# Moving the key and value projections of the second cross attention into the first routing stage, with DRAM between

## The chip, the cores and the metric

The kernel runs on one core of a Trainium2 chip. The metric is device time in microseconds (us) of one execution, the median of several. Engines: TensorE (PE, with its weight loads PEld), VectorE (DVE), ScalarE (ACT), GpSimd (POOL), and SyncE (SP), which only issues DMAs here.

## What is computed

Four residual layers over 64 samples of 128 tokens with 128 features, and a context of 77 tokens per sample:

```python
x = x + xattn0(layernorm(x), ctx)      # 16 heads of 8, keys and values from ctx
x = x + ffn0(layernorm(x))             # latent attention, then 4 experts, one per token
x = x + xattn1(layernorm(x), ctx)      # 8 heads of 64; k = ctx @ Wk, v = ctx @ Wv
x = x + ffn1(layernorm(x))             # 8 experts, two per token
```

The keys and values of the third layer depend on the context and on weights alone, not on x.

## The kernel before

Tokens stay in SBUF; 4 samples make a group, so there are NG = 16 groups of TG = 512 tokens. Every matrix is held as an fp16 high part and an fp16 low part, and `product` (lines 130 to 136) makes one product of three matmuls (high by high, high by low, low by high). Engines run straight lists of instructions and meet only at semaphores; each engine's list is in program order.

Five stages follow one another: the first cross attention (to about 380 us of the span), the latent attention (to 841 us), the first experts (`mixture`, to 1092 us), the second cross attention (`wide_attention`, to about 1520 us) and the second experts (`experts`).

**The routing part of `mixture`** (841 to 959 us) walks over the 16 groups. For group g, PE turns the normed rows of group g+1 (`turn`) and multiplies group g by the gate (`score`); after an even group it also ranks the pair before (`rank`). ACT copies the turned rows to fp16 (`split`) and sums squares for group g+2 (`squares`). DVE norms the rows of group g+1 (`norm`), makes the low part (`split`), and then, in odd groups, picks the expert of each of 1024 tokens (`pick`), in even groups turns ranks into row numbers (`stand`). POOL makes the inverse roots for group g+2 (`roots`) and sends the rows of a pair of groups to their places in DRAM by 8 indirect DMAs, four per group (`send`). After the last `stand`, SP loads the first tile of sorted rows once all sends have landed (line 2472), and the experts begin.

**The wide stage** runs 64 steps, one per sample b of group g, as a software pipeline. Per step PE does: `scores` (24 short matmuls, after the exponentials of the step before are done), in some steps transposes for later groups (`turn_rows`, `route.turn`), one quarter of the queries of group g+1 (`project("q")`), the output projection of step -3, `values` of step -2, one quarter of the keys of group g+1 (`project("k")`, line 1454, three matmuls of 308 columns), the values of this sample (`project_values`, line 1472, three matmuls of 512 columns), and the transposes of the weights of step -1 (`turn_weights`). ACT copies query parts (line 1595), takes the eight exponentials (line 1613), copies key parts (line 1597), attention outputs (line 1626), the values (line 1606) and the turned weights (line 1621). DVE takes the maxima (line 1710), low parts of queries (1699), keys (1702) and outputs (1719), the residual, and the norms and routing work for the second experts. POOL divides the weights by their sums (`share`, line 1837), splits the second experts' weights, adds the first experts' results (line 1866), makes roots, and from group 4 on sends rows for the second experts (`route.send`, line 1216, 8 per group). Queries and keys share one PSUM bank, pP; values, turned rows and the routing's turned rows share another, pR. SP fetches, per group, the experts' results of group g+4 (line 1889) and a piece of late weights (line 1900).

Functions that are quoted below: `product`, and of `mixture` and `wide_attention` what the change touches.

Of the kernel before, what the change touches and what calls it, by code (L numbers as in the profile page):

```python
# [33 lines left out]
Q_SCALE = -0.125  # L34
LN_EPS, RMS_EPS = 1e-5, 1e-6
# [1320 lines left out]
def wide_attention(nc, c, X, late, late_hi, late_lo, route, tables):  # L1356
# [4 lines left out]
    HB = WH_ // 2  # L1361
    with ExitStack() as ctx:
# [22 lines left out]
        Kh, Kl = sb("Kh", [P, 2, HB, GB * KC], F16), sb("Kl", [P, 2, HB, GB * KC], F16)  # L1385
        V = sb("V", [P, GB, WH_, WD], F32)
# [13 lines left out]
        v_ready, v_kept = sem("v_ready"), sem("v_kept")  # L1400
# [7 lines left out]
        def use(g, what, b=0):  # L1408

            if is_first(g):  # L1410
                return b + HB * int(what == "q")
            return lin(g, 2 * GB, 2 * b + int(what == "k"))
# [33 lines left out]
        def _(pe):  # L1446

            def project(what, g, b):
                wait(pe, evac, use(g, what, b))
                if what == "q":  # L1450
                    pe.wait_ge(x_lo, lin(g, 1, 1))
                    mm = product(pe, pP[:, :TG], W.of("w_q", b * P, P), (xh[:, g[1] % 2, :], xl[:, g[1] % 2, :]))
                else:
                    mm = product(pe, pP[:, :GB * KC], W.of("w_k", b * P, P), W.of("ctx", lin(g, GB * KC), GB * KC))
                mm.then_inc(used, 1)
# [7 lines left out]
            def project_values(g, b, nxt2):  # L1463
                wait(pe, v_kept, lin(g, GB, b))
                scored = routed(g)[1]
                if b == 0 and is_first(g):
                    pe.wait_ge(x_lo, 2)
                elif b == 1 and scored:
                    pe.wait_ge(route.lo_made, lin(scored, 1, 1))
                elif b == GB - 1 and nxt2:  # L1470
                    pe.wait_ge(x_lo, lin(g, 1, 3))
                product(pe, pR[:KC, :], W.of("ctx", lin(g, GB * KC, b * KC), KC),
                        W.of("w_v", 0, WHID)).then_inc(v_ready, 1)

            def scores(g, p, b):
                wait(pe, exp_done, lin(g, GB, b))
                if b == 0:
                    pe.wait_ge(evac, lin(g, 2 * HB, 2 * HB))
                q, k_ = slice(b * P, (b + 1) * P), slice(b * KC, (b + 1) * KC)
                for k in range(HB):  # L1480
                    for n, (left, right) in enumerate(((Qh, Kh), (Ql, Kh), (Qh, Kl))):
                        for o in range(2):
                            half = slice(WD * o, WD * (o + 1))
                            mm = pe.matmul(pS[:, o, k, :KC], left[half, p, k, q], right[half, p, k, k_],
                                           start=k == 0 and n == 0, stop=k == HB - 1 and n == 2,
                                           skip_group_check=True)
# [9 lines left out]
            def values(g, b):  # L1496
                pe.wait_ge(w_kept, lin(g, GB, b + 1))
                wait(pe, ol_done, lin(g, GB, b))
                for k in range(HB):
                    for o in range(2):  # L1500
                        half = slice(WD * o, WD * (o + 1))
                        mm = pe.matmul(pO[half, k, :], V[:KC, b, 2 * k + o, :], PT[:KC, b % 2, HB * o + k, :],
# [39 lines left out]
            def step(g, p, b, nxt, nxt2):  # L1542
# [3 lines left out]
                if b == GB - 1 and nxt2:  # L1546
                    pe.wait_ge(v_kept, lin(g, GB, b))
                    settle(pe, c)
                    turn_rows(shift(g, 2))
                if b == 1 and scored:  # L1550
                    pe.wait_ge(v_kept, lin(g, GB, b))
                    settle(pe, c)
                    route.turn(pe, scored, pR, 0)
                if nxt:
                    project("q", shift(g, 1), b)
# [12 lines left out]
            def finish():  # L1568
# [8 lines left out]
                pe.wait_ge(v_kept, NB)  # L1577
# [13 lines left out]
        def _(act):  # L1591
            def part(what, g, p, b):
                act.wait_ge(used, use(g, what, b) + 1)
                if what == "q":
                    act.activation(Qh[:, p, b, :], pP[:, :TG], ACT.Copy, scale=Q_SCALE).then_inc(hi_made, 1)
                else:
                    act.activation(Kh[:, p, b, :], pP[:, :GB * KC], ACT.Copy).then_inc(hi_made, 1)
# [4 lines left out]

            def keep_values(g, b):
                act.wait_ge(v_ready, lin(g, GB, b + 1))
                wait(act, pv_ready, lin(g, GB, b - GB + 1))
                act.activation(V[:KC, b].rearrange("k h d -> k (h d)"), pR[:KC, :], ACT.Copy).then_inc(v_kept, 1)

# [20 lines left out]
            def begin():  # L1628
                for b in range(HB):
                    part("k", (None, 0), 0, b)  # L1630
                    if b == 1:
                        rows_hi((None, 0))
                for b in range(HB):
                    part("q", (None, 0), 0, b)
                rows_hi((None, 1))

            def step(g, p, b, nxt, nxt2):
# [6 lines left out]
                if nxt:  # L1644
                    part("q", shift(g, 1), 1 - p, b)
                exps(g, b)
                if nxt:
# [1255 lines left out]
```

## Time and profile before

| | |
|---|---|
| median of 3 runs | 1819.71 us (1818.80 to 1823.86) |
| the profiled execution, span | 1818.3 us |
| PE busy | 1468.8 us (81%) |
| DVE busy | 1324.1 us (73%) |
| ACT busy | 1168.5 us (64%) |
| POOL busy | 790.0 us (43%) |

The span runs from the first to the last instruction. Busy shares are averages over stages that are limited by different engines, so the rows below are taken by stage. PE's granted clock is 1.00 at 2.4 GHz and 0.50 at 1.2 GHz.

### The profile page before, as it was taken

Reading aid. Unit: us, or ns where it says so; the run is one execution under the profiler, and the core shown is the slowest. Engines: PE = TensorE matmul, PEld = TensorE weight load, DVE = VectorE, ACT = ScalarE, POOL = GpSimd, SP = SyncE. Lnnn points to the kernel's source line nnn. Section 1 sums busy time; section 2 is a strip of 40 time slices with the busy share of each in tenths; the row PEclk is TensorE's granted clock in tenths of the full one; section 3 lists DMA queues with packets and bytes.
Section 4 is the critical chain, followed back from the end, with each engine's and each line's share of the span. In section 5 each row is a group of like instructions: output and inputs, shape, how many; then the busy total and the mean of one; then the engine's idle time right before and its main releaser. Section 6 shows DMA issues by size and latency. Waiting matters only on the chain. (4 is left out here: it accounts for less than half of the span.)

```text
span 1818.3 us, 61954 instructions
## 1 busy us (share of the span) xinstructions
PE 1468.8 (81%) x22193; PEld 1100.7 (61%) x22194; DVE 1324.1 (73%) x3697; ACT 1168.5 (64%) x2992; POOL 790.0 (43%) x836
## 2 busy tenths in 40 slices
PE   3999999937999999995217985999999986799990
PEld 2666666625666666664216872777767765677880
DVE  4887888748999999975544655788888885566665
ACT  2766666723565556555317984999999983577770
POOL 1000000022333333322873562448778777766660
PEclk9999999958999999997558996999999996899995
DMA  3222122000110011000112222001111112232228
GB/s 93 63 60 62 58 72 61 27 9 28 37 37 26 31 37 37 25 32 11 42 60 71 75 59 57 25 14 49 46 49 37 37 34 64 86 100 87 74 69 278
DMA packets 120153, 100.94 MB, mean 56 GB/s; under 512 B 18387, under 2 KB 111318, under 8 KB 119920
## 3 DMA queue, kind: packets, MB, share of 16 engines
q1 hardware_dynamic: 98000, 67.75, 12.9%
q0 software_dynamic: 12928, 25.60, 4.0%
q10 hardware_dynamic: 8992, 4.47, 0.8%
q8 instruction: 149, 2.44, 0.6%
q14 instruction: 84, 0.69, 0.1%
HBM read 43.44 MB, written 32.96 MB: 42 GB/s over the span
## 5 line engine op out<-in xcount | busy, mean ns | idle before, releaser
L2658 POOL DMA_INDIRECT e_back<-e_out_rows,e_G x142 | 147.2, 1037 | 77.2 <-issue 51.7
L1613 ACT ACTIVATE w_weights<-w_pS,w_ng 128x77 f32<-128x77 f32 x512 | 158.9, 359 | 21.7 <-DVE w_ng L1710 21.7
L581 ACT ACTIVATE m_PT<-m_pS 128x1024 f32<-128x1024 f32 x128 | 130.5, 1020 | 60.3 <-PE m_pS L451 58.5
L581 ACT ACTIVATE a_PT<-a_pS 77x1024 f32<-77x1024 f32 x128 | 130.6, 1020 | 48.1 <-PE a_pS L451 47.2
L732 DVE TENSOR_REDUCE m_mx<-m_pM 128x8 f32<-128x1024 f32 x128 | 155.6, 1216 | 6.3 <-PE m_pM L422 5.1
L1216 POOL DMA_INDIRECT e_rows<-re_R,re_index x128 | 130.0, 1016 | 55.3 <-issue 48.1
L2679 DVE TENSOR_TENSOR e_gl<-e_g,e_gh 128x512 f16<-128x512 f32 x142 | 98.3, 692 | 58.9 <-ACT e_g L2634 53.7
L854 POOL TENSOR_SCALAR a_var<-a_aggr 128x4 f32<-128x4 f32 x16 | 3.1, 194 | 290.3 <-DVE a_aggr L656 290.3
L1613 ACT ACTIVATION_READ_ACCUMULATOR w_weights<-w_pS,w_ng 128x1 f32 x512 | 122.1, 241 | 0.0
L2631 ACT ACTIVATE e_gh<-e_pU 128x512 f16<-128x512 f32 x142 | 84.9, 598 | 47.5 <-PE e_pU L136 47.5
L134 PE MATMUL e_pL<-YW,e_gh 128*128 x568 | 110.4, 222 | 1.7 <-DVE e_gl L2679 1.4
L1837 POOL TENSOR_TENSOR w_weights<-w_weights,w_rec 128x616 f32<-128x616 f32 x64 | 78.2, 1221 | 74.4 <-DVE w_rec L1715 74.0
L135 PE MATMUL e_pL<-YW,e_gh 128*128 x568 | 105.1, 223 | 0.1
L136 PE MATMUL e_pL<-YW,e_gl 128*128 x568 | 104.1, 221 | 0.0
L732 DVE TENSOR_REDUCE a_mx<-a_pM 128x8 f32<-128x616 f32 x128 | 101.1, 789 | 0.5 <-PE a_pM L422 0.5
L2262 POOL DMA_INDIRECT e_back<-e_out_rows,e_G x70 | 71.8, 1026 | 63.8 <-DVE e_out_rows L2413 49.5
L2401 DVE TENSOR_TENSOR e_gl<-e_g,e_gh 128x512 f16<-128x512 f32 x70 | 49.4, 706 | 48.4 <-ACT e_g L2197 46.0
L2634 ACT ACTIVATE e_g<-e_pU 128x512 f32<-128x512 f32 x142 | 84.1, 592 | 0.0
L134 PE MATMUL e_pU<-e_TH,YW 128*128 128x256 f16 x284 | 79.0, 278 | 1.5 <-DVE e_TL L2671 1.0
L136 PE MATMUL e_pU<-e_TH,YW 128*128 128x256 f16 x284 | 78.9, 278 | 0.0
L135 PE MATMUL e_pU<-e_TL,YW 128*128 128x256 f16 x284 | 78.9, 278 | 0.0
L2237 POOL DMA_INDIRECT e_rows<-e_R,e_index x64 | 63.1, 986 | 22.2 <-issue 17.7
(402 smaller groups left out, 5636.0 us busy)
## 6 DMA issues: line engine op xcount, KB each, us to landing
e_G<-e_rows SPq DMA_DIRECT2D x106, 132.0 KB, 2.3
e_B<-e_back SPq DMA_DIRECT2D x16, 512.0 KB, 6.9
X<-in_x SPq DMA_DIRECT2D x16, 256.0 KB, 3.3
Qs<-a_qh SPq DMA_DIRECT2D x64, 64.0 KB, 2.3
Qs<-m_qh SPq DMA_DIRECT2D x64, 64.0 KB, 2.1
Ks<-m_kh SPq DMA_DIRECT2D x32, 128.0 KB, 2.1
YW<-e_back SPq DMA_DIRECT2D x16, 256.0 KB, 3.1
w_stage<-in_late SPq DMA_DIRECT2D x16, 256.0 KB, 2.8
```

What stands on the lines that cost most here:

```text
L134: pe.matmul(out, lh, rh, start=first, stop=False, **kw)
L135: pe.matmul(out, lh, rl, start=False, stop=False, **kw)
L136: return pe.matmul(out, ll, rh, start=False, stop=last, **kw)
L581: act.activation(PT[:NK, b % 2, 8 * half:8 * half + 8, :], pS[:NK, :, :], ACT.Exp, scale=float(1.0 / np.sqrt(HD))).then_inc(exp_done, 1)
L732: dve.tensor_reduce(out=mx[:, 8 * half:8 * half + 8], in_=pM[:, :, :NK], op=ALU.max, axis=AX.X).then_inc(m_max, 1)
L1216: pool.indirect_dma_start(out=self.rows_dram, out_offset=bass.IndirectOffsetOnAxis(ap=self.index[:, q, b, r:r + 1], axis=0), in_=self.R[:, ...
L1613: ac = act.activation(weights[:, b % 2, n, :], pS[:, n // HB, n % HB, :KC], ACT.Exp, bias=ng[:, b % 2, n:n + 1], scale=-1.0, accum_out=sum ...
L1837: pool.tensor_tensor(weights[:, b % 2], weights[:, b % 2], rec[:, b % 2].rearrange("p (h o) -> p h o", o=1).to_broadcast([P, WH_, KC]), AL ...
L2631: act.activation(gh[:, u], pU[:, u], ACT.Gelu).then_inc(hi, 1)
L2634: act.activation(g32[:, half], pU[:, u], ACT.Gelu).then_inc(full, 1)
L2658: pool.indirect_dma_start(out=back, out_offset=bass.IndirectOffsetOnAxis(ap=G[:, r, s, D:D + 1].bitcast(I32), axis=0), in_=out_rows[:, r, ...
L2679: dve.tensor_tensor(gl[:, u], g32[:, half], gh[:, u], ALU.subtract).then_inc(lo, 1)
```

## The change

The 64 key projections and 64 value projections leave the wide stage, with the copies that ACT and DVE make of them. They are made in the routing part of `mixture`, group by group: four key products after `turn(g+1)` and ahead of `score(g)`, four value products after `score(g)` (and `rank`), in four PSUM banks that the experts use later. ACT copies the keys' high parts before `squares` and the values after it; DVE subtracts the keys' low parts at the end of its group, after `pick` or `stand`. SP writes each group's keys (128 x 4928 bytes) and values (77 x 8192 bytes) to DRAM from two staging buffers each, and waits for all of these writes before it goes on. In the wide stage SP fetches the keys and values of group g+1 during group g, after the fetches it had; `scores` and `values` wait for them in the first sample of a group. Keys have two buffers as before, values now two instead of one, where the context lay. The opening of the wide stage is put in another order, and waits on the copies of the values become waits on the parts that use the same bank.

The core of the diff:

```diff
@@ wide_attention
             def scores(g, p, b):
                 wait(pe, exp_done, lin(g, GB, b))
                 if b == 0:
-                    pe.wait_ge(evac, lin(g, 2 * HB, 2 * HB))
+                    pe.wait_ge(evac, lin(g, HB, HB))
+                    pe.wait_ge(k_in[p], 16 * (g[1] // 2 + 1))
...
             def values(g, b):
                 pe.wait_ge(w_kept, lin(g, GB, b + 1))
                 wait(pe, ol_done, lin(g, GB, b))
+                if b == 0:
+                    pe.wait_ge(v_in[g[1] % 2], 16 * (g[1] // 2 + 1))
...
             def begin():
-                for b in range(HB):
-                    project("k", (None, 0), b)
-                    if b == 1:
-                        turn_rows((None, 0))
-                for b in range(HB):
-                    project("q", (None, 0), b)
-                pe.wait_ge(x_lo, 1)
+                turn_rows((None, 0))
+                project((None, 0), 0)
                 turn_rows((None, 1))
+                for b in range(1, HB):
+                    project((None, 0), b)
...
                 if two:
                     values(*two)
-                if nxt:
-                    project("k", shift(g, 1), b)
-                project_values(g, b, nxt2)
                 if one:
                     turn_weights(*one)
...
                 exps(g, b)
-                if nxt:
-                    part("k", shift(g, 1), 1 - p, b)
                 if two:
                     output_hi(*two)
-                keep_values(g, b)
...
                 invert(g, b)
-                if nxt:
-                    part("k", shift(g, 1), 1 - p, b)
...
                 sp.dma_start(stage[:], late[:, bass.ds(lin(g, CL), CL)]).then_inc(late_loaded, 16)
+                if nxt:
+                    wait(sp, s_ready, lin(g, GB, 0))
+                    load_keys(g[1] + 1)
+                    wait(sp, pv_ready, lin(g, GB, 0))
+                    load_values(g[1] + 1)
...
             for g in range(4):
                 fetch((None, g))
+            load_keys(0)
+            load_values(0)
             route.bring(sp)
             tables.bring(sp)
@@ mixture, PE
+            def keys_ahead(g):
+                for k in range(HB):
+                    wait(pe, value_kept, GB * (g - 1) + k + 1)
+                    product(pe, pA[:, k, :GB * KC], W.of("w_k", k * P, P),
+                            W.of("ctx", g * GB * KC, GB * KC)).then_inc(ahead_made, 1)
+
+            def values_ahead(g):
+                for b in range(GB):
+                    pe.wait_ge(key_lo, HB * g + b + 1)
+                    product(pe, pA[:KC, b, :], W.of("ctx", (g * GB + b) * KC, KC),
+                            W.of("w_v", 0, WHID)).then_inc(ahead_made, 1)
...
                 if g + 1 < NG:
                     turn(g + 1)
+                keys_ahead(g)
                 score(g)
                 if g % GS == 0 and g:
                     rank(g // GS - 1)
+                values_ahead(g)
@@ mixture, ACT
             for g in range(NG):
                 split(g)
+                keys_ahead(g)
                 if not second and g + 2 < NG:
                     squares(g + 2)
+                values_ahead(g)
@@ mixture, DVE
+            def keys_ahead(g):
+                for k in range(HB):
+                    cols = slice(k * GB * KC, (k + 1) * GB * KC)
+                    dve.wait_ge(key_hi, HB * g + k + 1)
+                    dve.tensor_tensor(key_stage[:, g % 2, 1, cols], pA[:, k, :GB * KC], key_stage[:, g % 2, 0, cols],
+                                      ALU.subtract).then_inc(key_lo, 1)
...
                 if g % GS == GS - 1:
...
                     pick(g // GS)
                 elif g:
                     stand(g // GS - 1)
+                keys_ahead(g)
@@ mixture, SP
+            for g in range(NG):
+                sp.wait_ge(key_lo, HB * (g + 1))
+                sp.dma_start(c["keys"][g], key_stage[:, g % 2].rearrange("p l k -> p (l k)")).then_inc(keys_sent[g % 2], 16)
+                sp.wait_ge(value_kept, GB * (g + 1))
+                sp.dma_start(c["values"][g], value_stage[g % 2][:KC]).then_inc(values_sent[g % 2], 16)
+            for k in range(2):
+                sp.wait_ge(keys_sent[k], 16 * (NG // 2))
+                sp.wait_ge(values_sent[k], 16 * (NG // 2))
             sp.wait_ge(table, 1)
```

In `mixture`, ACT's `keys_ahead` copies the four key products to the high half of the staging buffer (after the write of group g-2 has landed) and its `values_ahead` copies the four value products to theirs, each as fast as PE makes them.

## Rows read from the trace of the kernel before

**Rows 1.** By stage, busy us: stretch, PE, PEld, DVE, ACT, POOL; clock, DMA.

```profile
846.00:940.00 94.00, 29.26 (x453) 22.50 (x452) 53.01 (x202) 31.93 (x128) 68.35 (x80) 0.50 0.11 37
1118.00:1226.00 108.00, 96.93 (x1337) 73.00 (x1338) 82.97 (x238) 99.71 (x400) 46.82 (x47) 0.99 0.08 22
1226.00:1512.00 286.00, 260.58 (x3593) 200.70 (x3591) 232.39 (x722) 253.88 (x982) 228.62 (x228) 0.98 0.14 42
```

**Rows 2.** Timeline of POOL in routing: a group's first send, and the next group's.

```profile
879.64 1.06 POOL L2237 DMA_INDIRECT e_rows<-e_R,e_index  x1 [0.20 <-issue]
...
886.09 1.06 POOL L2237 DMA_INDIRECT e_rows<-e_R,e_index  x1 [0.20 <-issue]
```

**Rows 3.** Timeline of routing: turn, scores, ranks, first tile load.

```profile
848.53 0.19 PE L134 MATMUL e_pL<-SH,e_XH 128*128 128x4 f16 x1
...
880.78 1.11 PE L2039 MATMUL e_pX<-ident,e_R 128*128 128x128 f32 x4 [4.73 <-DVE e_R L2290]
881.80 0.19 PE L134 MATMUL e_pL<-SH,e_XH 128*128 128x4 f16 x1
...
883.64 0.17 DVE L2356 CAST e_index<-e_slots 128x8 int32<-128x8 f32 x1
...
936.08 0.19 PE L134 MATMUL e_pL<-SH,e_XH 128*128 128x4 f16 x1 [1.79 <-DVE e_XL L2299]
...
938.60 0.19 DVE L2337 TENSOR_REDUCE e_group_sum<-e_either 128x4 f32<-128x32 f16 x1
...
958.73 3.29 SPq L2472 DMA_DIRECT2D e_G<-e_rows  x5
```

**Rows 4.** Timeline of POOL, wide stage, over two groups: its waits.

```profile
1276.10 1.01 POOL L1216 DMA_INDIRECT e_rows<-re_R,re_index  x1 [3.28 <-issue]
...
1313.93 1.22 POOL L1837 TENSOR_TENSOR w_weights<-w_weights,w_rec 128x616 f32<-128x616 f32 x1 [2.00 <-DVE w_rec L1715]
...
1325.24 1.01 POOL L1216 DMA_INDIRECT e_rows<-re_R,re_index  x1 [3.24 <-issue]
```

**Rows 5.** Timeline of ACT, wide stage: start and length of three copies.

```profile
1128.80 0.47 ACT L1597 ACTIVATE w_Kh<-w_pP 128x308 f16<-128x308 f32 x1
1129.10 0.62 ACT L1606 ACTIVATE w_V<-w_pR 77x512 f32<-77x512 f32 x1
1129.58 1.05 ACT L1621 ACTIVATE w_PT<-w_pW 77x1024 f32<-77x1024 f32 x1
```

**Rows 6.** Timeline of PE, wide stage, granted clock 1.00: key, value products.

```profile
1303.19 0.30 PE L134 MATMUL w_pP<-SH 128*128 128x308 f16 x1
...
1303.60 0.38 PE L134 MATMUL w_pR<-SH 128*77 128x512 f16 x1
```

**Rows 7.** Timeline of PE, wide stage, after a pause, at half clock.

```profile
1310.79 0.44 PE L134 MATMUL w_pP<-SH 128*128 128x308 f16 x1 [2.11 <-DVE w_Ql L1699]
...
1311.53 0.63 PE L134 MATMUL w_pR<-SH 128*77 128x512 f16 x1
1311.96 0.63 PE L135 MATMUL w_pR<-SL,SH 128*77 128x512 f16 x1
```

**Rows 8.** Groups by line, DVE, wide stage: the low halves of the keys.

```profile
L1702 DVE TENSOR_TENSOR w_Kl<-w_pP,w_Kh 128x308 f16<-128x308 f32 x60 | 27.9, 465 | 3.5
```

**Rows 9.** Busy time by 6 us slices around two such pauses.

```profile
1308.00:1314.00 6.00, 3.89 (x26) 2.73 (x21) 5.79 (x25) 3.73 (x19) 3.50 (x5) 0.72 0.07 24
...
1356.00:1362.00 6.00, 3.89 (x45) 2.99 (x42) 5.90 (x19) 3.18 (x18) 4.58 (x5) 1.00 0.07 23
```

**Rows 10.** The page's DMA issues: KB each, us to landing.

```profile
e_B<-e_back SPq DMA_DIRECT2D x16, 512.0 KB, 6.9
```

**Rows 11.** One line (DVE): ns shortest, median, longest, first and last start.

```profile
L1108 DVE SCALAR_TENSOR_TENSOR re_R<-X,re_aggr,re_rstd x64: 337/344/2591, 1162.4 to 1513.9; 128x128 f32<-128x128 f32 x64
```

**Rows 12.** Timeline of DVE and POOL, wide stage: four norms beside a share.

```profile
1305.99 3.44 DVE L1108 SCALAR_TENSOR_TENSOR re_R<-X,re_aggr,re_rstd 128x128 f32<-128x128 f32 x4
...
1307.19 1.23 POOL L1837 TENSOR_TENSOR w_weights<-w_weights,w_rec 128x616 f32<-128x616 f32 x1
```

More of the change, by code:

```diff
@@ L34 @@
 Q_SCALE = -0.125
+HB = WH_ // 2
+WK = HB * GB * KC
 LN_EPS, RMS_EPS = 1e-5, 1e-6
@@ L1399, in wide_attention @@
         x_turned, x_hi, x_lo = sem("x_turned"), sem("x_hi"), sem("x_lo")
-        v_ready, v_kept = sem("v_ready"), sem("v_kept")
+        k_in, v_in = [sem(f"k_in{k}") for k in range(2)], [sem(f"v_in{k}") for k in range(2)]
         s_ready, neg, exp_done = sem("s_ready"), sem("neg"), sem("exp_done")
@@ L1446, in _, with project @@
         def _(pe):
[L1448 to L1455, printed above, removed]
+            def project(g, b):
+                wait(pe, evac, use(g, b))
+                pe.wait_ge(x_lo, lin(g, 1, 1))
+                product(pe, pP[:, :TG], W.of("w_q", b * P, P),
+                        (xh[:, g[1] % 2, :], xl[:, g[1] % 2, :])).then_inc(used, 1)
             def turn_rows(g):
@@ L1591, in _, with part @@
         def _(act):
[L1592 to L1597, printed above, removed]
+            def part(g, p, b):
+                act.wait_ge(used, use(g, b) + 1)
+                act.activation(Qh[:, p, b, :], pP[:, :TG], ACT.Copy, scale=Q_SCALE).then_inc(hi_made, 1)
             def rows_hi(g):
@@ L1628, in begin @@
             def begin():
[L1629 to L1634, printed above, removed]
+                rows_hi((None, 0))
+                part((None, 0), 0, 0)
                 rows_hi((None, 1))
+                for b in range(1, HB):
+                    part((None, 0), 0, b)
             def step(g, p, b, nxt, nxt2):
@@ L1755, in step @@
                 if nxt:
-                    part("q", shift(g, 1), 1 - p, b)
+                    part(shift(g, 1), 1 - p, b)
                 if three:
@@ L1974, in mixture @@
         sent = [sem(f"sent{k}") for k in range(KEEP)]
+        ahead_made, key_hi, key_lo, value_kept = sem("ahead_made"), sem("key_hi"), sem("key_lo"), sem("value_kept")
+        keys_sent, values_sent = [sem(f"keys_sent{k}") for k in range(2)], [sem(f"values_sent{k}") for k in range(2)]
         brought = sem("brought")
@@ L2154, in split, with values_ahead @@
                 act.activation(XH[:, g % 2, :], pX[:, g % 2, :], ACT.Copy, **scale).then_inc(hi_made, 1)
+            def keys_ahead(g):
+                for k in range(HB):
+                    act.wait_ge(ahead_made, 2 * GB * g + k + 1)
+                    if k == 0:
+                        wait(act, keys_sent[g % 2], 16 * (g // 2))
+                    act.activation(key_stage[:, g % 2, 0, k * GB * KC:(k + 1) * GB * KC], pA[:, k, :GB * KC],
+                                   ACT.Copy).then_inc(key_hi, 1)
+            def values_ahead(g):
+                for b in range(GB):
+                    act.wait_ge(ahead_made, 2 * GB * g + HB + b + 1)
+                    if b == 0:
+                        wait(act, values_sent[g % 2], 16 * (g // 2))
+                    act.activation(value_stage[g % 2][:KC, b * WHID:(b + 1) * WHID], pA[:KC, b, :],
+                                   ACT.Copy).then_inc(value_kept, 1)
             if not second:
@@ L2766, in build @@
             c[f"{tag}_back"] = nc.dram_tensor(f"{tag}_back", (NB * P * choices, D), F32, kind="Internal").ap()
+        c["keys"] = nc.dram_tensor("w_keys", (NG, P, 2 * WK), F16, kind="Internal").ap()
+        c["values"] = nc.dram_tensor("w_values", (NG, KC, GB * WHID), F32, kind="Internal").ap()
         operands = ExitStack()
```

84 lines of the change are left out of this document (35 added, 49 removed).

## The prediction

> **What bounds the kernel now.** First the busy times by stage [rows 1]. In routing (the first stretch) POOL is the busiest engine, 68.35 of 94 us; PE has 29.26 us of work, and that at a granted clock of 0.50. POOL's timeline shows why it sets the pace: the first send of one group starts at 879.64, that of the next at 886.09 [rows 2], so a group costs 6.45 us there, four sends and a root. PE is ahead of it while places last: from the first score, 848.53, to the last, 936.08 [rows 3], are 15 intervals of 5.84 us, and the backlog is worked off between 936.08 and the first tile load at 958.73 [rows 3], a tail of 22.65 us. PE has room in time there, but its order is a chain: turn, score, and then the answer of DVE.
>
> In the first 108 us of the wide stage (groups 0 to 4 roughly, steps of 5.1 us) ACT is busy 99.71 us and PE 96.93; POOL has half the time free. In the later 286 us ACT is busy 253.88, PE 260.58, DVE 232.39 and POOL 228.62 [rows 1]: no engine is clearly ahead. There the question is who waits. POOL's timeline over two groups, 1276.10 to 1325.24, is 49.14 us (6.14 us a step), and its own waits in it that are not for its sends' own pace are the 2.00 us for DVE's reciprocals and the 3.24 us ahead of the next group's first send [rows 4], together 5.24 us. So from group 5 on POOL, with 43.9 us of work per pair of groups, stands close behind everything else.
>
> **Part 1, what leaves the wide stage.** ACT's copies of keys, values and weights start at 1128.80, 1129.10 and 1129.58 [rows 5]: a key copy costs 0.30 us of ACT and a value copy 0.48, 0.78 us a step. PE: at full clock the key product starts at 1303.19 and the value product at 1303.60 [rows 6], so 0.41 us; at half clock the first value matmul takes 0.43 us of PE, from 1311.53 to the next at 1311.96 [rows 7], so 0.215 at full and 0.645 for three; 1.05 us a step. DVE: 0.465 us for a low half [rows 8].
> Groups 0 to 4, some 20 steps: ACT loses 0.78 a step, 15.6 us at most; the rest of a step (exponentials after scores and maxima) is a chain that doesn't shrink, so I take 0.62 a step, -12.5 us.
> Groups 5 to 15, 5.5 pairs: POOL's work is unchanged, so the stage can lose at most its 5.24 us of waits per pair, 28.8 us. The other engines lose 0.5 to 1.05 us a step, 4 to 8 us a pair, about enough. POOL's waits for DVE's results will not all go; I take two thirds and a little more, -20 us.
> The beginning loses four key products (4 x 0.41) and their low halves (4 x 0.465), 3.5 us if all of it lay on the path; the norm of group 0 runs beside a part. I take -2.5 us, with ends -3.5 and +1 (the two new fetches may hold up others).
> Sum of the wide stage: -12.5 - 20 - 2.5 = -35 us; the ends are -15 (after group 4 nothing comes) and -48 (all that can go, 15.6 + 28.8 + 3.5).
>
> **Part 2, what routing gains.** PE's list per group becomes turn, four key products, score (and rank), four value products. The first value product waits for DVE's first low half, and DVE makes these only after `pick` or `stand`, which wait for the score or the rank. So PE has nothing to do from the score's start to the end of `stand` (881.80 to 883.64 and its 0.17, 2.01 us) or of `pick` (936.08 to 938.60 and 0.19, 2.71 us) [rows 3], and 0.48 us more for the first low half. DVE's norm of the next group, behind the wait, lies beside the value products. The chain of one group is turn + keys + (score to pick or stand) + low half + values + some 0.2 us of handing on.
> At full clock (turn 1.11 us at half [rows 3], so 0.56): 0.56 + 4 x 0.41 + 2.01 + 0.48 + 4 x 0.645 + 0.2 = 7.5 us for even groups, 8.2 for odd, mean 7.8.
> At half clock (key product 0.74 us, 1310.79 to 1311.53, value product 3 x 0.43 = 1.29 us [rows 7]): 1.11 + 2.96 + 2.01 + 0.48 + 5.16 + 0.2 = 11.9 us, odd 12.6, mean 12.3.
> Which clock? The stage ran at 0.50 with PE 31% busy [rows 1]; now PE will be about 68% busy, with one pause of 2.5 to 3 us in each group. The nearest pauses are those of the wide stage: PE idle 2.11 us ahead of 1310.79 [rows 7], after which the slice of 6 us shows 0.72; the slice at 1356, with a pause of the same kind, shows 1.00 [rows 9]. Of four such pauses that I read three lowered the clock and this one did not. A mean of 0.72 over 6 us is (1 - 0.72) x 6 / 0.5 = 3.4 us at half speed, that is some 1.6 us of PE work lost each time. With two thirds of the groups paying it: 7.8 + 1.0 = 8.8 us a group.
> POOL (6.45 us a group) is then no longer what paces it, and its backlog is gone. ACT adds four key and four value copies, 0.30 and 0.48 apart [rows 5], some 3.2 to 4.4 us, beside 31.93 us of 94 now [rows 1], which fits in 8.8.
> The sum: first score 3 us later for the key products before it, 851.5; 15 x 8.8 = 132, last score at 983.5, against 936.1. The tail: 2.7 for pick, 0.5 and some 4 for low halves and values ahead of the last rank, 1.4 for rank and stand, then the last pair's 8 sends at about 1.3 us, 10.4, and 2.4 to the load: 21.4 us, 1 us less than now. Routing: +47.4 - 1 = **+46 us**, with ends +30 (full clock) and +100 (half clock throughout).
>
> **Part 3, transfers and waits.** Per group SP writes 1.26 MB. At the best rate of a row, 37 GB/s at a share of 0.11 [rows 1], the engines would need some 3.7 us; at that of the fetched rows, 512 KB in 6.9 us [rows 10], 17 us. A staging buffer has two groups, 17.6 us, until ACT waits for it, and both writes run beside each other; so I take nothing, 17 us a group being the far end. SP's new waits in routing (low halves, values, and all writes landed) stand ahead of the fills and the first tile load; these wait anyway for the last 8 sends, over 10 us after the last values. If the last write outlived that cover, its excess of up to some 7 us would show. In the wide stage SP waits for the last scores and values of the group before, then fetches; behind it are the next results and late weights, needed more than a step later. A fetch has at least 5 steps, over 22 us, and needs 17 at the worst: nothing. PE's waits for them and for PSUM parts are then for things long done.
>
> **A stretch that speaks against it.** One norm of the second experts' rows takes DVE 344 ns in the median and 2591 at the longest [rows 11]; four of them, begun at 1305.99, took 3.44 us in place of 1.4, with POOL's share running from 1307.19 to 1308.42 inside them [rows 12]. The Trainium skill, page "SBUF — State Buffer", section "Who interferes with whom", has it that a DVE instruction with two SBUF inputs and a GpSimd instruction that reads SBUF shut each other out completely. The trace agrees, by the 3.44 in place of 1.4. By that rule a closer-packed POOL would hold up DVE more often, and the third rival below, at its time, would be likelier than I make it.
>
> **Result.** +46 - 35 = +11 us on the profiled 1818.3 us span, 1829.3; the median of the runs shown stands 1.4 us above that span, so about **1831 us**.
>
> **The rivals.**
> First, faster: the granted clock stays at 1.00, since the key and value products fill PE. Routing then costs its lower end, +30, and in the wide stage no stretch at half speed (3.4 us each, as above) is left to hold up what the lighter engines could do, so that it takes its whole end, -48: 1819.7 - 18 = 1802 us. For it: one pause of the four. Against it: the other three, and the longer pauses in routing. It decides from where fewer than one group in five loses clock: then the interval between scores is below 8.2 us.
> Second, slower: routing stays at half clock, 12.3 us a group: +100 - 35, 1885 us. For it: 0.50 in the whole stretch now. Against it: PE will be more than twice as busy.
> Third, slower: POOL takes the place of ACT from group 5 on; its waits remain, because DVE's norms stretch beside it [rows 11, 12] and make its inputs late again. Wide -15 only: 1819.7 + 31 = 1851 us. For it: POOL's 43.9 of 49.14 us [rows 4]. Against it: ACT and PE, busy 89 and 91% [rows 1], do make part of those waits.
> Fourth, the writes go at the slow rate, one after the other, 17 us a group, and ACT waits for its buffers: 15 x 17 = 255 instead of 132, 1955 us.
>
> **How the numbers follow.** Forecast 0.45, first rival 0.27, third 0.13, second 0.08, fourth 0.02, anything else 0.05. The forecast alone spans some 1815 to 1848 (8 to 10 us either way for the clock, as much for the wide stage). A range of 1798 to 1866 leaves out the second and fourth rival and the fringe of the others. A measurement of this kernel can tell about 0.3%, 5.5 us, from no change. Faster than that: the first rival and a tail of the forecast, 0.29; within it, 0.15, nearly all of it from the forecast; slower 0.56.
>
> **What would show it.** Routing: 8.8 us between scores (7.8: full clock, 12.3: half), the pause of 2.5 to 3 us on PE ahead of each group's first value product, a mixed granted clock, POOL with idle time, the first tile load 46 us later. Wide: steps of 5.1 us become 4.4 to 4.5 in groups 0 to 4, POOL's 5.24 us of waits a pair become under 2, PE never waits long for fetched keys or values. It is wrong if DVE's low halves don't hold up PE, if the clock goes to one level and stays, or if the steps after group 4 keep 6.1 us.

## The result and the profile after

The changed kernel takes 1843.69 us (median of 4 runs, 1834.61 to 1846.86) beside 1821.78 us for the kernel before (4 runs, one more than above): ratio 1.0117, 95% interval 1.0087 to 1.0147. The profiled execution has a span of 1832.3 us, 14.0 above the 1818.3 us of the one before. It was the shortest of the four, and the medians lie 21.9 us apart, so the account below holds for one execution; the scatter of 12 us was not traced further.

Where the 14.0 us come from (starts of the first tile load, of the first and the last maxima of the wide stage, and the span's end):

```
                                      before      after   difference
first tile load of the experts        958.73     990.51      +31.8
from there to the first maxima        161.94     158.53       -3.4
first to last maxima of wide stage    371.94     357.21      -14.7
from there to the end                 325.69     326.05       +0.4
```

Routing, the timeline of the changed kernel (start, length, instruction, idle time before it and what ended it), as in [rows 3]:

```profile
847.74 0.21 PE L136 MATMUL e_pL<-SH,e_XH 128*128 128x4 f16 x1
...
914.55 0.17 DVE L2368 CAST e_index<-e_slots 128x8 int32<-128x8 f32 x1
...
915.15 0.41 PE L136 MATMUL e_pU<-SH 128*77 128x512 f16 x1 [1.51 <-DVE e_key_stage L2444]
...
923.06 0.41 PE L136 MATMUL e_pU<-SH 128*77 128x512 f16 x1 [2.42 <-DVE e_key_stage L2444]
...
923.95 0.57 PE L137 MATMUL e_pU<-SL,SH 128*77 128x512 f16 x1
924.32 0.63 PE L138 MATMUL e_pU<-SH,SL 128*77 128x512 f16 x1
...
968.50 0.18 PE L136 MATMUL e_pL<-SH,e_XH 128*128 128x4 f16 x1 [0.47 <-DVE e_XL L2311]
...
990.51 4.74 SPq L2500 DMA_DIRECT2D e_G<-e_rows  x8
```

PE's pause ahead of the value products is there in nearly every group, ended by the keys' low half: 1.51 us behind `stand`, 2.42 behind `pick`. After the longer one the value matmuls slow down from 924 us on, and follow each other by 0.43 in place of 0.22 us. The 15 intervals between scores sum to 120.8 us, 8.05 on average: 7.2 us in groups with `stand`, 7.9 with `pick`, and more in the five in which the clock fell: 8.74 in one with `stand`, 9.4 to 9.6 in four with `pick`. The waits of PE between 850 and 966 us hold little else:

```profile
PE e_pU L136 <- DVE e_key_stage L2444: 27.6, 14, 2.5
PE e_pX L2019 <- DVE e_R L2302: 1.1, 1, 1.1
```

(total us, times, longest). Busy times by stretch (columns as in [rows 1]): routing of the changed kernel; then groups 0 to 4 and 5 to 14 of its wide stage:

```profile
846.00:969.00 123.00, 93.46 (x807) 58.83 (x805) 72.71 (x243) 86.08 (x251) 70.25 (x80) 0.92 0.50 180
...
1149.00:1259.00 110.00, 93.90 (x1305) 71.34 (x1304) 79.70 (x238) 93.46 (x388) 52.90 (x54) 0.89 0.27 78
1259.00:1489.00 230.00, 195.41 (x2887) 152.56 (x2886) 183.72 (x574) 196.13 (x789) 192.03 (x192) 0.94 0.32 97
```

The same groups in the kernel before:

```profile
1121.00:1235.00 114.00, 103.94 (x1429) 78.66 (x1430) 87.17 (x258) 107.24 (x428) 53.81 (x55) 1.00 0.09 26
1235.00:1476.00 241.00, 225.46 (x3117) 173.59 (x3114) 198.43 (x612) 223.25 (x869) 192.35 (x192) 0.98 0.13 41
```

ACT's busy time fell by 13.8 us in groups 0 to 4 and by 27 in 5 to 14, and PE's by 10 and 30, but the stretches shrank by 4 and 11 us only. POOL's work is the same. The waits of PE in the wide stage say what took over, before (1121 to 1493 us):

```profile
PE w_pP L134 <- DVE w_Ql L1699: 13.8, 10, 2.1
...
PE w_pW L1493 <- POOL w_weights L1837: 1.8, 5, 0.4
PE w_pS L1484 <- ACT w_weights L1613: 1.4, 2, 0.9
```

and after (1149 to 1506 us):

```profile
PE w_pW L1479 <- POOL w_weights L1797: 29.9, 27, 2.3
PE w_pS L1470 <- ACT w_weights L1587: 23.6, 23, 3.3
```

The key and value products had stood just ahead of the transposes of the weights. Without them PE stands still there until POOL's share or ACT's exponentials are done. From group 5 on POOL all but sets the pace where no norms are held up (see the table below). Its timeline over the two groups from 1297.74 to 1343.36, 45.62 us, has one longer wait left, 1.85 us ahead of the next group's first send; before, such a pair took 49.14 us with 5.24 us of these waits [rows 4]:

```profile
1297.74 1.01 POOL L1218 DMA_INDIRECT e_rows<-re_R,re_index  x1 [1.85 <-issue]
...
1343.36 1.00 POOL L1218 DMA_INDIRECT e_rows<-re_R,re_index  x1 [1.85 <-issue]
```

No wait for a fetched key or value is among PE's waits; a fetch of keys took 4.1 us (the page's DMA issues). After such pauses the clock falls; the first slice below lies in group 2, the others in groups 6 and 11:

```profile
1194.00:1200.00 6.00, 4.34 (x53) 3.53 (x55) 4.38 (x15) 6.00 (x27) 2.43 (x3) 0.76 0.01 3
...
1284.00:1290.00 6.00, 5.50 (x71) 4.25 (x72) 4.69 (x14) 4.77 (x17) 5.34 (x7) 0.72 0.08 23
1404.00:1410.00 6.00, 5.93 (x67) 4.66 (x69) 3.07 (x5) 3.87 (x14) 5.34 (x7) 0.72 0.08 25
```

Summed over slices of 2 us, as (1 - clock) / 0.5, PE was at half clock for 49 us from 1092 to 1520 us before, and for 104 us from 1120 to 1540 us after.

### The profile page after: what moved, and what is told of

Its sections match the earlier page's. It is cut to its first block and busy times, and to the rows that moved or that the text cites. A ratio compares the mean times of both kernels' runs of the same rounds, so it can differ in the third digit from the quotient of the medians.

```text
span 1832.3 us, 61912 instructions
## 1 busy us (share of the span) xinstructions
PE 1490.5 (81%) x22193; PEld 1109.0 (61%) x22194; DVE 1327.2 (72%) x3697; ACT 1181.3 (64%) x2992; POOL 795.6 (43%) x836
## 3 DMA queue, kind: packets, MB, share of 16 engines
q8 instruction: 148, 2.42, 0.6%
## 5 line engine op out<-in xcount | busy, mean ns | idle before, releaser
L2686 POOL DMA_INDIRECT e_back<-e_out_rows,e_G x142 | 151.8, 1069 | 71.3 <-issue 49.5
L1587 ACT ACTIVATION_READ_ACCUMULATOR w_weights<-w_pS,w_ng 128x1 f32 x512 | 113.4, 221 | 0.0
L1479 PE MATMUL w_pW<-ident,w_weights 128*77 128x128 f32 x512 | 75.5, 294 | 30.1 <-POOL w_weights L1797 30.1
L2274 POOL DMA_INDIRECT e_back<-e_out_rows,e_G x70 | 72.1, 1030 | 63.2 <-DVE e_out_rows L2425 49.2
L1479 PEld LDWEIGHTS w_pW<-ident,w_weights 128*77 128x77 f32 x512 | 60.2, 156 | 44.0 <-POOL w_weights L1797 38.2
L2413 DVE TENSOR_TENSOR e_gl<-e_g,e_gh 128x512 f16<-128x512 f32 x70 | 49.3, 704 | 47.9 <-ACT e_g L2209 45.4
```

The costliest lines, as they stand in the source:

```text
L1479: mm = pe.transpose(pW[:KC, h, :], weights[:, b % 2, h, :], c["ident"][:])
L1587: ac = act.activation(weights[:, b % 2, n, :], pS[:, n // HB, n % HB, :KC], ACT.Exp, bias=ng[:, b % 2, n:n + 1], scale=-1.0, accum_out=sum ...
L2686: pool.indirect_dma_start(out=back, out_offset=bass.IndirectOffsetOnAxis(ap=G[:, r, s, D:D + 1].bitcast(I32), axis=0), in_=out_rows[:, r, ...
```

## The experiments

Edits are shown against the changed kernel, and `...` stands for what is left out. The lengths of the wide stage's groups, from one group's first maxima to the next's (the last: to its last maxima), in the profiled executions; * marks a group near whose end four norms of the second experts' rows took 2.4 us or more from the first's start to the last's end (1.14 undisturbed), which is called held up below:

```
before         20.4 23.2  23.7  23.8  23.2  25.3* 23.8 25.3* 23.9 25.3* 23.2  25.2* 23.8 23.0  22.7 16.2
after          22.2 20.9  22.3  22.7  22.1  22.1  23.7 22.0  23.5 27.6* 22.0  26.0* 21.9 20.8  20.4 17.0
after_same     20.2 20.9  22.4  21.6  22.1  22.1  23.7 21.9  23.6 27.5* 22.0  26.0* 21.9 20.8  20.4 17.1
early_lows     20.2 20.9  21.5  22.5  20.9  25.9* 22.0 26.0* 21.9 26.0* 21.8  26.0* 23.3 20.8  20.4 17.1
fill_all       20.4 22.8  22.6  22.7  22.0  25.6* 23.6 25.5* 24.7 25.5* 23.5  25.6* 22.0 23.0* 21.6 16.5
fill_first     20.2 22.1  21.5  21.6  20.9  22.1  23.6 22.0  23.6 22.1  24.2  21.5  23.6 22.9* 21.5 17.1
values_only    21.3 22.0  22.5  22.4  22.0  25.7* 21.8 25.6* 21.9 25.6* 21.9  25.8* 21.9 23.3* 21.4 16.8
both_fill_add  20.1 23.2* 22.5* 22.6* 20.9  22.1  24.2 22.1  25.6 22.1  24.3  24.6* 22.9 23.4  20.3 17.1
```

**after_same: the changed kernel again.**

> The changed kernel once more, for a second trace and to compare the others with. Expected: 1.012 times the kernel before, as timed; first tile load of the first experts near 990 us, first to last maxima of the wide stage near 357 us, the granted clock at half for some 100 us between 1120 and 1540 us. If single drops of the clock are chance, their number and places differ between the two traces; if they follow from fixed pauses of TensorE, they are in the same places.

Measured: 1838.6 us, ratio 1.0121 (1.0086 to 1.0155); first tile load at 993.14, maxima 354.2 us apart, 94 us at half clock from 1090 to 1540 us. In routing six of the seven intervals with `pick` lasted over 9 us, not four, and none with `stand`; in the wide stage the single drops come in groups 2, 4, 6 and 8 to 12, as in the first trace, where group 3 had one too. The drops follow the pauses; only how many of routing's pauses end in one varies. Two differences between the traces give prices: group 3 took 22.7 us with a drop and 21.6 without one, and group 0 took 22.2 us in the first trace, where PE ran at half clock for a further 7 us from 1159 on, and 20.2 in the second. The norms are held up in the same two groups, 9 and 11, in both.

**route_only: routing makes, writes; nobody reads.** The wide stage is that of the kernel before.

```diff
-                    pe.wait_ge(k_in[p], 16 * (g[1] // 2 + 1))
...
+                if nxt:
+                    project("k", shift(g, 1), b)
+                project_values(g, b, nxt2)
...
-                    load_keys(g[1] + 1)
...
-                    load_values(g[1] + 1)
```

> The routing part of the change alone: keys and values are made and written to DRAM in routing, but the wide stage makes its own as in the kernel before and reads none of them. If the two parts add, routing costs what the trace of the changed kernel shows, +32 us (1.0175 times before), and the wide stage is as before: first to last maxima 372 us, five single drops of the clock. By the prediction's own number it would be +46 us (1.025). If routing's writes disturb what follows, the wide stage is longer than 374 us.

Measured: 1860.13 us, ratio 1.0214 (1.0197 to 1.0231), +39 us. First tile load at 992.80, +34.1; maxima 375.1 us apart (+3), last maxima to the end +3. Routing's cost is that of its own 15 intervals and not of the wide stage. Of the 6 us behind it, 2.6 are in group 0 (23.0 us beside 20.4), whose first 10 us ran at clock 0.50, where the kernel before had 1.00; the 3 us after the last maxima stay without a cause.

**wide_only: the wide part alone.**

```diff
-                keys_ahead(g)
+                if g == 0:
+                    keys_ahead(g)
...
-                sp.wait_ge(key_lo, HB * (g + 1))
-                sp.dma_start(c["keys"][g], key_stage[:, g % 2]...
+                sp.wait_ge(key_lo, HB)
+                sp.dma_start(c["keys"][g], key_stage[:, 0]...
```

> The wide part alone: routing makes keys and values of group 0 only, and these are written to DRAM for all 16 groups, so that the wide stage fetches as much as in the changed kernel (its keys and values after group 0 are those of group 0). If the parts add: routing +1 to +5 us, the wide stage 357 us from first to last maxima, and in all -15 us (0.992). By the prediction's number for the wide stage -35 us (0.981). If writes are what costs routing its time, the first tile load comes some 30 us late here too.

Measured: 1819.26 us, ratio 0.9992 (0.9981 to 1.0003). Expected was -15 us in all. From the first tile load on it is -14.8: 844.8 us to the end, beside 859.6 before; the changed kernel has -17.8 there, and here four groups have held-up norms (5, 7, 9 and 11, 26.0 to 27.5 us) in place of two. But the first tile load came at 977.09, +18.4 us: the 32 writes, issued at once, took the DMA engines to a share of 0.82 to 0.86 from 860 to 920 us (0.13 before), and three intervals between scores were 14.4, 12.1 and 10.8 us. DVE's norms waited for POOL's sends to land (850 to 956 us), of which the kernel before shows none:

```profile
DVE e_R L2306 <- DMA e_rows<-e_R,e_index: 31.9, 5, 10.2
```

In the changed kernel, where the writes are spread, the share is 0.50 and DVE's norms wait once, 0.6 us, for a send to land. The wide part's value is confirmed to 3 us; the run as a whole measured its own burst as well.

**fill_all: TensorE as loaded as before.**

```diff
+            def fill(g, b, nxt, nxt2):
...
+                if nxt:
+                    product(pe, pR[:, :GB * KC], W.of("w_k", b * P, P), W.of("w_q", 0, GB * KC))
+                product(pe, pR[:KC, :], W.of("w_k", 0, KC), W.of("w_v", 0, WHID))
...
                 if two:
                     values(*two)
+                fill(g, b, nxt, nxt2)
                 if one:
                     turn_weights(*one)
```

> The changed kernel, and in each step of the wide stage TensorE also makes, in the place of the old key and value products, one product of the old key's size and one of the old value's size into the idle bank; nobody reads them, ScalarE and VectorE copy nothing. Theory 1 (the clock takes back the gain: without these products TensorE pauses over 2 us in each group and then runs at half speed): the time at half clock in the wide stage falls from 104 to about 50 us, and the stage from 357 to about 342 us in spite of 64 x 1.05 us more work; in all some 1.003 times before. Theory 2 (the steps hang on the chain of maxima, exponentials and shares, and the half clock lies in slack): the time at half clock falls just so, but the stage stays at 357 us. Theory 3 (TensorE's work itself is what the wide stage gained from): the stage goes back to 365 to 372 us, 1.016 to 1.02 times before.

Measured: 1844.01 us, ratio 1.0141 (1.0120 to 1.0163); half clock 60 us, maxima 367.8 us apart. By the numbers it is theory 3. But the table shows where the 10.6 us more than in the changed kernel lie: groups 2 to 4 are as there, and groups 5, 7, 9 and 11, all four now with norms of 4.0 to 4.1 us, take 4.5 us more in sum. The rest is spread over groups 1, 8, 10, 13 and 14 (1.2 to 2.2 us each), less 1.8 in group 0. So about half of what came back is VectorE's held-up norms and not PE's work, and the run doesn't tell the theories apart.

**fill_first: filler in the pause alone.**

```diff
                     values(*two)
+                if b == 0 and nxt2:
+                    pe.wait_ge(x_lo, lin(g, 1, 2))
+                    fill(8)
                 if one:
```

> The changed kernel with eight matmuls of 512 columns that nobody reads (8 x 0.216 = 1.7 us at full clock) ahead of the weight transposes, in the first step of each group alone, where the changed kernel's TensorE pauses 2 to 3.3 us. If each loss of clock after these pauses costs its 1.7 us of TensorE work on the path (theory 1), the time at half clock in the wide stage falls from some 100 to under 65 us and the stage from 354 to 357 us (first to last maxima) to about 342 us. If the half clock lies in slack (theory 2), it falls just so and the stage stays within 3 us. If TensorE's order is itself on the path there, so that any work in it delays the transposes (theory 3, which the filling of every step favoured), the stage grows by 5 us or more.

Measured: 1831.27 us, ratio 1.0052 (1.0031 to 1.0072), some 7 to 12 us under the changed kernel. Maxima 350.4 us apart, half clock 71 us. The waits of PE for share and exponentials from 1150 to 1500 us:

```profile
PE w_pW L1479 <- POOL w_weights L1804: 17.9, 27, 1.7
PE w_pS L1470 <- ACT w_weights L1594: 13.0, 23, 2.5
```

Groups 2 to 4, which had lost clock, are 0.8 to 1.2 us shorter: so much does a drop cost there. Group 1, which had lost none, is 1.2 us longer by the filler. Groups 6 and 8, which had lost clock too, are as they were within 0.1 us: there the half clock lay in slack. Groups 9 and 11, where the norms are no longer held up, are 10.0 us shorter in sum (27.6 and 26.0 to 22.1 and 21.5), but groups 10 and 12 to 14 are 7.1 us longer, 13 with held-up norms of its own, so that groups 5 to 15 gained 2.9 us in all. Theory 1 holds in groups 2 to 4, theory 2 in 6 and 8. Two groups without held-up norms take 45.6 us here as in the changed kernel, with POOL all but busy throughout.

**early_lows and early_both: two orders in routing.**

```diff
                 split(g)
+                keys_ahead(g)
...
                     stand(g // GS - 1)
-                keys_ahead(g)
```

> The changed kernel with VectorE's low halves of the keys ahead of pick and stand in place of behind them. The prediction's chain says that TensorE's pause of 1.5 (stand) or 2.4 us (pick) ahead of the value products then goes: intervals between scores of 7.2 to 9.6 us become some 6.9 us, first to last score 121 us becomes some 105 to 112 us, the first tile load comes 10 to 15 us earlier, 1.004 to 1.007 times before. Rival: the norm of the next group but one, behind pick on VectorE, comes later by the 1.6 us of low halves, and TensorE waits as long for it ahead of its turn: no change.

Measured: 1831.58 us, ratio 1.0058 (1.0038 to 1.0078); first to last score 112.1 us, first tile load 981.39, 9 us earlier. The pause was on the path, for 9 of the 10 to 15 us expected. The rival's wait came too. PE's waits from 850 to 960 us are

```profile
PE e_pX L2019 <- DVE e_R L2302: 25.5, 14, 2.9
```

so PE waits nearly as long as it did for the low halves (27.6 us), now for the norm ahead of its turn. Of the gain some 3 us are losses of clock, three in place of five. early_both adds, on ACT, `split(g + 1)` ahead of `values_ahead(g)`:

> As the last, and ScalarE copies the turned rows of the next group before it copies the values of this one, so that the next group's score doesn't wait for four value products and their copies. With both, TensorE's 5.3 us a group at full clock fits beside POOL's 6.45 us: first to last score some 97 to 102 us, no long pauses, full clock; routing costs +10 us in place of +32 over the kernel before, in all 0.998 to 1.002 times before. If the order on VectorE alone was the cause, it is no better than the last.

Measured: 1824.62 us, ratio 1.0037 (1.0018 to 1.0057); 109.1 us between the scores, first tile load 977.95. Better, though not the 97 to 102 us. What PE waits for now, and what DVE does (850 to 955 us; the clock is 0.98 from 870 on):

```profile
PE e_pX L2019 <- DVE e_R L2304: 26.0, 14, 3.2
```

```profile
DVE e_R L2304 <- DMA e_rows<-e_R,e_index: 13.7, 5, 3.7
DVE e_R L2304 <- POOL e_rstd L2237: 11.2, 9, 2.6
```

The norm needs a row buffer whose sends have landed, or POOL's roots, so POOL is next in line after all, but at 7.2 us a group and not 6.45. POOL's waits between 870 and 955 us show what the difference is:

```profile
POOL e_var L2234 <- ACT e_sq L2137: 11.8, 11, 3.5
```

Its roots wait for ACT's squares, mostly 0.6 to 0.8 us a group; the kernel before has no such wait between 870 and 936 us. ACT's squares stand behind its copies of the keys. DVE's waits for sends to land, 13.7 us here and 0.6 in the changed kernel, may come from the writes (share 0.57); no run separates that.

**values_only: half of the change.** Values are made in routing and fetched a sample at a time; keys stay. ACT copies the next group's turned rows ahead of the values, as in early_both.

```diff
-                keys_ahead(g)
                 score(g)
...
-                    pe.wait_ge(key_lo, HB * g + b + 1)
+                    wait(pe, value_kept, GB * (g - 1) + b + 1)
...
-                split(g)
...
+                if g + 1 < NG:
+                    split(g + 1)
...
+                    for b in range(1, GB):
+                        sp.wait_ge(pv_ready, lin(g, GB, b + 1 - GB))
+                        load_values(g[1], b)
```

> Half of the change: values alone are made in routing (TensorE 2.6 us a group, ScalarE 4 x 0.5 to 0.6 us behind the next group's turned rows, VectorE nothing), written to DRAM, and fetched in the wide stage a sample at a time into the old single buffer; keys stay as in the kernel before. Routing stays paced by POOL at 6.45 us a group: +0 to +4 us. The wide stage loses 0.48 us of ScalarE and 0.645 us of TensorE a step, while the key products stay ahead of the transposes: -8 to -12 us, in all 0.994 to 0.998 times before. If POOL and the chain of maxima and exponentials set the steps whatever ScalarE and TensorE do: no gain, 1.000 to 1.002.

Measured: 1814.78 us, ratio 0.9967 (0.9954 to 0.9980): faster than both kernels. First tile load 960.05, +1.3; maxima 361.9 us apart, -10.1. Routing hides the values nearly whole: POOL keeps its 6.45 us a group, and no value product waits for DVE. The four held-up groups of the kernel before are there as they were.

**Four combinations.**

values_fill is values_only with the filler ahead of its key product:

```diff
                     values(*two)
+                if b == 0 and nxt2:
+                    pe.wait_ge(x_lo, lin(g, 1, 2))
+                    fill(8)
                 if nxt:
                     project("k", shift(g, 1), b)
```

> Values alone made in routing, as in values_only, and the filler of eight matmuls in the first step of each group, here ahead of the key product, where that kernel's TensorE pauses 1.6 to 2.8 us. If the drops of the clock after these pauses cost time as fill_first showed (wide stage 4 to 7 us shorter), the wide stage goes from 362 to some 357 us, the whole from 1814.8 to some 1810 us, 0.994 times before. If POOL sets these groups (its pair of groups 47.5 us in values_only), no change beyond 0.1%.

both_fill is early_both's edits and fill_first's together, and both_fill_warm adds to it:

```diff
             def begin():
+                warm(36)
                 turn_rows((None, 0))
+                warm(3)
                 project((None, 0), 0)
...
```

> The whole change with early_both's two orders in routing and fill_first's filler in the wide stage. If both causes are separate, both gains add: early_both 1824.6 us less the 7 to 12 us that fill_first gained, 1813 to 1818 us, 0.996 to 0.9985 times before. If the drops only move to other pauses, 1822 to 1826 us.

> As both_fill, and TensorE makes 36 matmuls of 512 columns that nobody reads in the 14 us in which it waits for the first normed rows of the wide stage, and two or three ahead of each of the query products after. The changed kernels run 17 to 41 us at half clock from the end of the first experts into the second or third group. If that half clock costs time (theory 1), first maxima come 2 to 3 us earlier after the experts' last product and group 0 takes 20 us: 3 to 5 us in all against both_fill. If the start hangs on the norms and copies, no change.

values_fill: 1812.93 us, 0.9964 (0.9951 to 0.9977), the lowest of all, though not told apart from values_only; single drops are gone, and the maxima are 361.4 us apart (361.9): in groups that POOL and the held-up norms set, the clock is worth nothing. both_fill: 1819.38 us, 0.9992 (0.9981 to 1.0004), 5 us under early_both by the medians and 8 by the ratios, beside the 7 to 12 expected. both_fill_warm: 1819.50 us, no change: group 0 went from 21.2 to 19.0 us, and in the profiled execution groups 7 and 10 with held-up norms (25.8 and 28.1 us) took more than that back.

both_fill_add moves POOL's addition:

```diff
                 if b == 0:
                     late_high(g)
+                    if not is_first(g) and g[1] + EARLY - 1 < NG:
+                        add(shift(g, EARLY - 1))
...
-                if b == 3 and (g[0] is not None or g[1] + EARLY < NG):
-                    add(shift(g, EARLY))
```

> As both_fill, but POOL adds the first experts' results in the first step of the next group, behind its late weights, in place of the end of the fourth step. In the changed kernel that addition and the share behind it run beside four norms of VectorE, which then take 3.6 us in place of 1.4. If POOL and VectorE holding each other up there is what still sets the groups after the fourth (the prediction's third rival), the long norms shrink to some 2.4 us and the groups get 0.5 to 1 us shorter, 5 to 10 us in all. If POOL's own work sets them (43.9 us a pair of groups), or the addition only stretches something else of VectorE, no change within 3 us.

Measured: 1827.51 us, 1.0040 (1.0027 to 1.0053), 8 us slower than both_fill. The longest four norms are 3.2 us, but now in groups 1 to 3, and other groups got longer (25.6). The move shifted the collision rather than removed it; that it is the cause of the long groups is not proved by this run.

## Why the prediction was right, and where it was wrong

The sign was right, and the median lies inside the range: slower had 0.56. On the profiled span the sum came near, +14.0 us beside +11. That is luck in two ways. Two terms were mis-sized by 14 and 17 us against each other. And the profiled execution is the shortest of its four: the median, 1843.69 us, is 12.7 above the forecast 1831, 21.9 above that of the kernel before, and nearer to the 1851 of the third rival.

**Routing, +46 forecast, +31.8 measured.** The chain was right: turn, keys, score, DVE's answer, low half, values, with POOL no longer the pace, and early_lows showed that the pause stood on the path. At full clock the groups took 7.2 and 7.9 us, beside 7.5 and 8.2. The larger part of the miss is the clock: two thirds of the groups were to lose it, one third did (five of 15 intervals, six in the second trace, each some 1.6 us over its kind, as taken). The pause of 1.51 us cost clock once in two traces, the one of 2.42 in four and in six of seven; the prediction had put both at 2.5 to 3 us, since it counted them from the score's start. With the shorter chain that is 11 us (120.8 beside 132). The other 3.8: the first key products were to delay the first score by 3 us, and it came at 847.74, earlier than 848.53 [rows 3]; they had ended by the time at which the score begins without them. The tail was 22.0 us (21.4 forecast).

**The wide stage, -35 forecast, -17.8 measured** with all that follows the first tile load. The begin term held (-3.4, with the experts' last microsecond, beside -2.5). Groups 0 to 4: -12.5 forecast, -4.1 in the first trace and -7.1 in the second. The step that failed is that ACT's 0.62 us a step would come out as time: ACT did lose 13.8 us, but PE's products had filled PE's waits, and what stands there now is a pause with a loss of clock behind it, some 1 us in each of groups 2 to 4, and half clock into group 0. The clock is only part of it: with the filler these groups sum to 106.3 us, -8.0, and PE still waits 8.5 us there for ACT's exponentials (14.4 without it). A smaller slip: 5.1 us a step was the first group's; groups 1 to 4 took 5.8 to 5.95. Groups 5 to 15: -20 forecast, -10.7 measured. Where no norms are held up the size came as forecast: POOL's two pairs of groups from 1252 to 1343 us take 45.67 and 45.62 us, 3.4 to 3.5 under those before (20 over 5.5 pairs is 3.6). The next two pairs take 49.57 and 47.91 us, 1.1 more and 1.1 less than before. This is the third rival in its mechanism, in two of the eleven groups: 27.6 and 26.0 us where the other full groups are 20.4 to 23.7. The timeline of DVE and POOL at the first of them, as in [rows 12]:

```profile
1374.48 3.64 DVE L1110 SCALAR_TENSOR_TENSOR re_R<-X,re_aggr,re_rstd 128x128 f32<-128x128 f32 x4
1378.04 0.79 DVE L1676 TENSOR_REDUCE w_ng<-w_pS 128x8 f32<-128x616 f32 x1
```

```profile
1374.66 1.28 POOL L1826 TENSOR_TENSOR X<-X,YW 128x512 f32<-128x512 f32 x1
1375.89 1.22 POOL L1797 TENSOR_TENSOR w_weights<-w_weights,w_rec 128x616 f32<-128x616 f32 x1
```

The maxima come behind the norms, the exponentials behind the maxima, and PE stands still for 3.3 us at 1381.59. The Trainium skill, "SBUF — State Buffer", section "Who interferes with whom", states that a DVE instruction with two inputs in SBUF and a GpSimd instruction that reads SBUF shut each other out. The trace agrees: the four norms, whose rows and inverse roots both lie in SBUF, take 3.64 us in place of 1.14, and the 2.50 us more are the lengths of the two POOL instructions beside them, 1.28 and 1.22. In every kernel of the table a starred group from 5 to 11 lasted 24.6 to 27.6 us and an unstarred one 21.5 to 25.6, most under 24. The kernel before had four of them, so the change did not bring them in; it left two, in both of its traces, and fill_first none there, by timing that nobody chose. early_lows has the changed kernel's wide stage with all four: there groups 5 and 6 take 47.9 us together, as 7 and 8 do, only 1.2 under the kernel before. So two thirds of the 3.5 us a pair hang on whether norms are held up, and not, as the prediction had it, on lighter ACT and PE; whether these moved the timing is not shown.

**The other rivals.** The clock did not stay full (first) and did not stay half (second); in routing it was granted at 0.92 on average. The writes (fourth) cost next to nothing in the changed kernel, where they are spread: share 0.50, one wait of 0.6 us; wide_only shows that a burst of them would. SP's new waits and the fetches held nothing up, as costed.

**Open.** The other executions of the changed kernel are 3 to 16 us longer than the profiled ones, and it scatters more (16 us in after_same, 5 in the kernel before over 13 runs). The longest have the lowest mean granted clock (0.920 at 1846.86 and 1850.09 us, 0.926 and 0.927 in the profiled ones). More losses of clock or more groups with held-up norms would do that; neither was shown. Nor were the last 3 us of route_only.

## What to carry to other kernels

Work moved out of a pipelined stage was worth here what the engine that sets the pace gained, and the engine that loses the most may have used that work to stand out its waits: look in the row of waits for what it stands in front of before counting it as gain. Work moved into a stage with idle engines was hidden only where nothing in its chain waited for the engine that answers last there: values alone cost 1.3 us in routing, and with keys, whose low halves stand behind `pick`, 31.8; early_both, with better orders on DVE and ACT, still cost 19.2. Move the half that is free of the chain.

## What was not expected of the hardware

PE's clock, granted at 0.50 through the whole of routing before, was 0.92 on average with PE busy for 93 of 123 us, and fell after pauses of 2.42 us in ten of 14 cases in two traces, after those of 1.51 us in one; in the wide stage the fall cost about 1 us where PE was on the path and nothing where POOL was. Four norms of VectorE took between 1.13 and 4.15 us, by what POOL did beside them. With 32 queued writes at a DMA share of 0.86, DVE's norms waited up to 10.2 us for POOL's sends to land, and single intervals of routing doubled.
